# Attention rewritten with transposed projections and row stacks filled by transfers

### What does this kernel compute?

```python
def _L0_attn_ref(hidden_states, w_qkv, w_o):
    B, S, H = hidden_states.shape            # 4, 512, 256
    num_heads = 16
    head_dim = H // num_heads                # 16
    qkv = jnp.einsum('bsh,oh->bso', hidden_states, w_qkv)
    qkv = jnp.transpose(qkv.reshape(B, S, 3, num_heads, head_dim), (2, 0, 3, 1, 4))
    q, k, v = (qkv[0], qkv[1], qkv[2])
    scores = jnp.einsum('bhqd,bhkd->bhqk', q, k) * (1.0 / jnp.sqrt(jnp.float32(head_dim)))
    causal = jnp.tril(jnp.ones((S, S), dtype=bool))
    scores = jnp.where(causal, scores, jnp.finfo(scores.dtype).min)
    probs = jax.nn.softmax(scores, axis=-1)
    attn = jnp.einsum('bhqk,bhkd->bhqd', probs, v)
    attn = jnp.transpose(attn, (0, 2, 1, 3)).reshape(B, S, H)
    return jnp.einsum('bsh,oh->bso', attn, w_o)
...
x = L0_attn_hidden_states                    # (4, 512, 256), float32
x = x + 0.5 * _L0_ffn_ref(_layernorm(x), Wg, w1, w2)      # mixture of 8 experts, 2 of them a token
x = x + _L0_attn_ref(_layernorm(x), w_qkv, w_o)
x = x + 0.5 * _L0_ffn_ref(_layernorm(x), Wg, w1, w2)
```

### What does the change do?

The queries and keys are now projected already turned (weights as the stationary operand, 512 tokens as the moving one), so that the transposes of the stacks and the copies by GpSimd fall away. The high and low parts are written to a staging tile, and 12 transfers within SBUF, 128 KB each, fill the stacks of eight heads. A score matmul contracts over one head's rows alone: the two heads of a pair are two matmuls, on rows 0 to 63 and on rows 64 to 127, into two PSUM banks. The mask is added by two matmuls of 64 rows a head where one of 128 rows did it, and the key scores have no mask matmuls any more. VectorE and ScalarE take two heads an instruction. The work is cut into sixteen units of four heads, whose order on every engine comes from one written list; the row and key scores have two double banks each. The normalization uses GpSimd's power instead of ScalarE's root, and the residual rows stay in SBUF. The query stack's maxima go by two transfers a unit instead of four.

```diff
@@ -90,11 +92,20 @@
         pool.affine_select(self.not_first[:], self.not_first[:], [[0, E], [1, T]], ALU.is_gt, 0.0, base=0,
                            channel_multiplier=0).then_inc(self.filled, 1)
-        pool.affine_select(self.hide_later[:], self.hide_later[:], [[-1, P]], ALU.is_ge, NEG, base=0,
-                           channel_multiplier=1).then_inc(self.filled, 1)
-        pool.affine_select(self.hide_later_t[:], self.hide_later_t[:], [[1, P]], ALU.is_ge, NEG, base=0,
-                           channel_multiplier=-1).then_inc(self.filled, 1)
-        pool.wait_ge(self.filled, 18)
+        HALF_ROWS = P // 2
+        for half in range(2):
+            rows = slice(half * HALF_ROWS, (half + 1) * HALF_ROWS)
+            pool.wait_ge(self.filled, 17 + 6 * half)
+            for part in range(2):
+                at = part * HALF_ROWS
+                pool.affine_select(self.pick[rows, part, :], self.pick[rows, part, :], [[-1, P]], ALU.not_equal, 1.0, base=at,
+                                   channel_multiplier=1).then_inc(self.filled, 1)
+                pool.affine_select(self.hide_half[rows, part, :], self.hide_half[rows, part, :], [[-1, P]], ALU.is_ge, NEG,
+                                   base=at, channel_multiplier=1).then_inc(self.filled, 1)
+                pool.affine_select(self.hide_half_t[rows, part, :], self.hide_half_t[rows, part, :], [[1, P]], ALU.is_ge, NEG,
+                                   base=-at, channel_multiplier=-1).then_inc(self.filled, 1)
+        pool.wait_ge(self.filled, 29)
         pool.sem_inc(self.ready, 1)
...
+    FIRST, LAST = -4, UNITS - 1
+    def step_plan(v):
+        unit, later = 0 <= v < UNITS, 0 <= v + 1 < UNITS
+        work = []
+        b, at = (v + PER_BATCH) // PER_BATCH, v % PER_BATCH
+        if b < BATCH:
+            work = [("rows", b)] if at == 0 else [("values_in", b)] if at == 2 else [("stacks", 2 * b + at // 2)]
+        scores = [("scores", v + 1, n) for n in range(6)] if later else []
+        keys = [("keys", v, p, j) for p in range(2) for j in range(3)] if unit else []
+        turns = [("turns", v if unit else None, head_turn(v))] if unit or head_turn(v) else []
+        outputs = [("outputs", v - 1, v - 2)] if 0 <= v - 1 < UNITS else []
+        project = [("project", (v - 7) // PER_BATCH)] if v >= 7 and v % PER_BATCH == 3 and v < UNITS else []
+        normal = [("normalize", (v + 1) // PER_BATCH + 1)] if v % PER_BATCH == 3 and (v + 1) // PER_BATCH + 1 < BATCH else []
+        if v < -1:
+            return work
+        if v == -1:
+            return normal + work + scores
+        if v % 2 == 0:
+            front = work + turns + scores[:2] + keys[:1]
+            rest = [scores[2:3], keys[1:2], outputs, keys[2:3], scores[3:4], keys[3:4], scores[4:5], keys[4:5], scores[5:6], keys[5:6]]
+            return front + sum(rest, [])
+        front = normal + scores[:1] + turns + scores[1:2] + keys[:1]
+        rest = [scores[2:3], keys[1:2], outputs, keys[2:3], scores[3:4], keys[3:4], scores[4:5], keys[4:5], scores[5:6], work,
+                project, keys[5:6]]
+        return front + sum(rest, [])
+    def head_turn(v):
+        if v >= PER_BATCH and v % 2 == 0:
+            b, k = (v - PER_BATCH) // PER_BATCH, v % PER_BATCH // 2
+            return (b, k) if v < UNITS else None
+        return None
+    PLAN = [("weights", 0), ("normalize", 0), ("weights", 1)]
+    for v in range(FIRST, UNITS):
+        PLAN += step_plan(v)
+    last = BATCH - 1
+    PLAN += [("turns", None, (last, 0)), ("outputs", UNITS - 1, UNITS - 2), ("outputs", None, UNITS - 1),
+             ("turns", None, (last, 1)), ("project", last)]
...
@@ -762,618 +774,476 @@
         def sem(name):
             return enter(nc.semaphore(f"at_{name}"))
+        w_raw = sb("w_raw", [P, 8, D])
         w_hi = sb("w_hi", [P, 16, P], F32R)
         w_lo = sb("w_lo", [P, 16, P], F32R)
+        xn = sb("xn", [P, QT, D])
         xt = sb("xt", [P, 2, DK, SEQ], F32R)
-        row_stack = [sb(f"row_stack{i}", [P, 2, UNIT_HEADS, STACK]) for i in range(2)]
+        pre_hi = sb("pre_hi", [P, 2, SEQ], F32R)
+        pre_lo = sb("pre_lo", [P, 2, SEQ], F32R)
         q_stack = [sb(f"q_stack{i}", [P, PAIRS, SEQ], F32R) for i in range(2)]
-        k_stack = [sb(f"k_stack{i}", [P, 2, PAIRS, SEQ], F32R) for i in range(2)]
-        v_ones = [sb(f"v_ones{i}", [P, QT, UNIT_HEADS, 32]) for i in range(2)]
-        maxima = sb("maxima", [P, QT, 2, PAIRS])
-        minus_max = sb("minus_max", [P, QT, 2, 2, PAIRS])
-        max_t = sb("max_t", [4 * PAIRS, SEQ])
-        xt_all = sb("xt_all", [P, 2, DK, TOK - SEQ], F32R)
-        norm = Norm(nc, enter, enter, "at", x, x, stats)
...
+        minus_half = sb("minus_half", [P, T])
+        ps_front = enter(nc.psum_tensor("at_ps_front", [P, 4, 512], F32))
+        ps_keys = enter(nc.psum_tensor("at_ps_keys", [P, 4, 512], F32))
+        def front_banks(item):
+            n = FRONT_AT[item] % 2
+            return ps_front[:, 2 * n:2 * n + 2, :]
+        def keys_banks(item):
+            n = KEYS_AT[item] % 2
+            return ps_keys[:, 2 * n:2 * n + 2, :]
+        def score_shape(n):
+            qt = (0, 1, 2, 2, 3, 3)[n]
+            return qt, (qt + 1) * P, (n % 2,) if n > 1 else (0, 1)
...
-                             ).then_inc(xt_loaded, 16)
-            def insert_max(b, hh):
-                sp.wait_ge(max_t_ready, 2 * b + hh + 1)
+            def stacks(f):
+                item = ("stacks", f)
+                if f >= 2:
+                    sp.wait_ge(keys_made, KEYS_AT[("keys", 2 * f - 3, 1, 2)] + 1)
+                else:
+                    sp.wait_ge(stacks_ready, 4)
+                sp.wait_ge(hi_done, HI_AT[item] + 1)
+                for to, slots, which in ((q_stack, (0, 1), 0), (k_stack, (0, 2), 1)):
+                    for slot in slots:
+                        for odd in range(2):
+                            row = odd * STACK + slot * HD
+                            sp.dma_start(to[f % 2][row:row + HD, :, :].bitcast(F32),
+                                         pre_hi[odd * STACK:(odd + 1) * STACK, which, :].bitcast(F32)).then_inc(stack_in, 16)
+                sp.wait_ge(front_v, FRONT_V[FRONT_AT[item]])
+                for to, slot, which in ((q_stack, 2, 0), (k_stack, 1, 1)):
+                    for odd in range(2):
+                        row = odd * STACK + slot * HD
+                        sp.dma_start(to[f % 2][row:row + HD, :, :].bitcast(F32),
+                                     pre_lo[odd * STACK:(odd + 1) * STACK, which, :].bitcast(F32)).then_inc(stack_in, 16)
+            def insert_max(v):
+                sp.wait_ge(front_a, FRONT_A[FRONT_AT[TURNS_OF[v]]])
+                first = 2 * (v % 2)
                 for odd in range(2):
-                    for c in range(2):
-                        row = odd * STACK + MAX_ROW + c
-                        sp.dma_start(q_stack[hh][row:row + 1, :, :].bitcast(F32),
-                                     max_t[(2 * odd + c) * PAIRS:(2 * odd + c + 1) * PAIRS, :]).then_inc(max_in, 16)
+                    row = odd * STACK + MAX_ROW
+                    sp.dma_start(q_stack[v // 2 % 2][row:row + 2, first:first + 2, :].bitcast(F32),
+                                 max_t[v % 2][4 * odd:4 * odd + 4, :]).then_inc(max_in, 16)
...
+                                       ALU.mult, ALU.add).then_inc(rows_normed, 1)
+            def clear(v, kt):
+                j = (0, 1, 2, 2)[kt]
+                pool.wait_ge(keys_a, KEYS_A[KEYS_AT[("keys", v, 1, j)]])
+                block_of = probs[v % 2][:, :, KEY_AT[kt]:KEY_AT[kt] + P]
+                pool.affine_select(block_of, block_of, [[0, GROUP], [1, P]], ALU.is_ge, 0.0, base=0,
+                                   channel_multiplier=-1).then_inc(cleared, 1)
+            for item in PLAN:
...
+            def halves(item, hi):
+                act.wait_ge(front_made, FRONT_AT[item] + 1)
+                act.activation(hi, front_banks(item), ACT.Copy).then_inc(hi_done, 1)
...
+            def keys(v, p, j):
+                item = ("keys", v, p, j)
+                first, end = KEY_AT[KEY_STEPS[j][0]], KEY_AT[KEY_STEPS[j][-1] + 1]
+                act.wait_ge(keys_made, KEYS_AT[item] + 1)
+                act.activation(probs[v % 2][:, 2 * p:2 * p + 2, first:end], keys_banks(item)[:, :, 0:end - first], ACT.Exp,
+                               scale=float(HD) ** -0.5).then_inc(keys_a, 1)
...
+            chain = Chain(v_, chained)
+            def low(item, to, hi):
+                v_.wait_ge(hi_done, HI_AT[item] + 1)
+                v_.tensor_tensor(to, front_banks(item), hi.bitcast(F32), ALU.subtract).then_inc(front_v, 1)
...
+            def scores(v, n):
+                item = ("scores", v, n)
+                qt, keys, pairs = score_shape(n)
+                v_.wait_ge(front_made, FRONT_AT[item] + 1)
+                banks = front_banks(item)[:, :, 0:len(pairs) * keys].rearrange("p o (a c) -> p o a c", c=keys)
```

(251 more changed lines are left out.)

566 lines of the change are left out of this document (160 added, 406 removed).

### What does the profiler show before the change?

The page is one execution under the profiler, slowest core; times in us unless marked ns, Lnnn a source line. Parts: engine busy times, 40 slices in busy tenths (PEclk is TensorE's granted clock), DMA queues, the critical chain, the costliest instruction groups (busy, mean ns, idle before and its releaser), DMA issues. The chain is left out here.

```text
span 958.9 us, 16489 instructions
## 1 busy us (share of the span) xinstructions
PE 824.3 (86%) x5884; PEld 723.0 (75%) x5884; DVE 490.9 (51%) x1038; ACT 413.2 (43%) x743; POOL 303.7 (32%) x388
## 2 busy tenths in 40 slices
PE   4459999999997367999999999875469999999996
PEld 2349999999997355677677667542459999999995
DVE  7734534455441586665765675415924543445440
ACT  4014544445442233566465555534024553445531
POOL 1163445444233400211211221110263445544233
PEclk9769999999999589999999999877779999999998
DMA  9043345423422400101101101006054235442312
GB/s 342 9 156 83 78 132 133 112 81 83 109 23 23 153 1 2 45 3 46 46 0 45 45 0 45 3 1 198 1 170 111 77 89 138 123 119 45 97 22 22
DMA packets 52553, 72.15 MB, mean 75 GB/s; under 512 B 6272, under 2 KB 44160, under 8 KB 52480
## 3 DMA queue, kind: packets, MB, share of 16 engines
q1 hardware_dynamic: 37152, 52.71, 16.5%
q0 software_dynamic: 15360, 18.90, 10.6%
HBM read 53.49 MB, written 18.87 MB: 75 GB/s over the span
## 5 line engine op out<-in xcount | busy, mean ns | idle before, releaser
L997 ACT ACTIVATE at_probs<-at_ps_keys 128x896 f32<-128x896 f32 (+1 forms) x128 | 96.0, 759 | 86.8 <-PE at_ps_keys L1286 77.6
L558 DVE SCALAR_TENSOR_TENSOR second_h_lo<-second_ps_h,second_h_hi 128x320 fp32r<-128x320 f32 x128 | 62.0, 491 | 114.5 <-ACT second_h_hi L411 105.1
L558 DVE SCALAR_TENSOR_TENSOR first_h_lo<-first_ps_h,first_h_hi 128x320 fp32r<-128x320 f32 x128 | 62.0, 491 | 114.1 <-ACT first_h_hi L411 107.2
L337 POOL DMA_INDIRECT out_dram<-second_scaled,second_add_now x40 | 68.5, 1714 | 127.3 <-ACT second_scaled L404 125.3
L337 POOL DMA_INDIRECT after_first<-first_scaled,first_add_now x40 | 68.5, 1714 | 127.2 <-ACT first_scaled L404 125.2
L657 PE MATMUL first_ps_o<-first_w_hi,first_h_hi 128*128 128x256 f32 x320 | 91.7, 286 | 0.0
L657 PE MATMUL second_ps_o<-second_w_hi,second_h_hi 128*128 128x256 f32 x320 | 91.7, 286 | 0.0
L657 PE MATMUL second_ps_o<-second_w_lo,second_h_hi 128*128 128x256 f32 x320 | 90.5, 283 | 0.0
L657 PE MATMUL second_ps_o<-second_w_hi,second_h_lo 128*128 128x256 f32 x320 | 90.5, 283 | 0.0
L657 PE MATMUL first_ps_o<-first_w_lo,first_h_hi 128*128 128x256 f32 x320 | 90.5, 283 | 0.0
L657 PE MATMUL first_ps_o<-first_w_hi,first_h_lo 128*128 128x256 f32 x320 | 90.5, 283 | 0.0
(11 more groups left out here) (266 smaller groups left out, 2017.1 us busy)
## 6 DMA issues: line engine op xcount, KB each, us to landing
first_w_raw<-in_L_ffn_w_dram SPq DMA_DIRECT2D x16, 1024.0 KB
second_w_raw<-in_L_ffn_w_dram SPq DMA_DIRECT2D x16, 1024.0 KB
at_xt<-at_xt_all SPq DMA_DIRECT2D x3, 1024.0 KB, 4.8
x<-_attn_hidden_states_dram SPq DMA_DIRECT2D x4, 512.0 KB, 5.8
normed_rows<-first_xn SPq DMA_DIRECT2D x4, 512.0 KB, 6.6
x<-after_first SPq DMA_DIRECT2D x4, 512.0 KB, 7.2
at_x_now<-after_first SPq DMA_DIRECT2D x4, 512.0 KB, 5.3
out_dram<-x SPq DMA_DIRECT2D x4, 512.0 KB, 3.2
```

The lines of the kernel that those rows point to most:

```text
L337: pool.indirect_dma_start(sum_rows, bass.IndirectOffsetOnAxis(ap=add_now[par][:, s:s + 1], axis=0), scaled[par][:, s, :], None, bounds_che ...
L558: v.scalar_tensor_tensor(h_lo[:, f, a * HALF:(a + 1) * HALF], ps_h[:, f % 2, a, 0:HALF], 0.0, h_hi[:, f, a * HALF:(a + 1) * HALF].bitcast( ...
L997: act.activation(probs[h // GROUP][:, h % GROUP, columns], keys_columns(half), ACT.Exp, scale=float(HD) ** -0.5).then_inc(exped, 1)
```

### How fast was the old version?

| what | value |
| --- | --- |
| median of three runs | 962.03 us (957.91 to 962.97) |
| the profiled execution: its time, its span | 960.69 us, 958.9 us |
| TensorE matmul busy over the span | 824.3 us (86%) |
| TensorE weight load | 723.0 us (75%) |
| VectorE, ScalarE, GpSimd busy | 490.9 (51%), 413.2 (43%), 303.7 (32%) us |
| granted TensorE clock, mean | 0.933 of full |
| reload of split, turned rows within SBUF, 1,024 KB (page, part 6) | 4.8 us from issue to landing |
| row-wise first stage of the attention, 320 to 360 us | TensorE busy 25.57 of 40 us at a clock of 0.72 |

### What happened to the run time?

Run time went up by 3.2%.

The changed kernel takes 991.63 us (median of 8 runs, 989.56 to 993.49) against 961.71 us before: 1.0316 times as long, 95% interval 1.0297 to 1.0334. The forecast was 920 us.

A forecast was written before the change was run, and what follows sets the result against it. TensorE was taken to bound the attention: 11.5 us of work plus 2.5 us of waits make 14 us a unit against 16.1, some 34 us saved over 16 units, plus 8 us in the first; 920 us, range 875 to 968.

The forecast's parts named there:

- TensorE sets the pace, and its work falls from 16.1 to about 11.5 us for four heads, by 4.6: Attention's key scores: TensorE is the bound; without transposes and with row halves side by side, 16.1 us falls near 11.5.
- The transfers' waits add 2.5 us a unit: Attention units: waits for transferred maxima and stack transfers add 2.5 us to each unit's TensorE work, making 14 us.
- 1.5 MB of stack transfers at the rate of 1 MB in 4.8 us: Filling the attention stacks: 1.5 MB for two units, set beside an earlier 1 MB that landed in 4.8 us.
- The clock stays full: Attention: unstated assumption; TensorE's work was priced from a window busy 38.88 of 40 us at full clock.
- VectorE and ScalarE need about 10 and 9 us for four heads: Attention units: by present shares about 10 and 9 us, somewhat less with two heads an instruction.
- The first unit is 8 us shorter: First attention unit: shorter by four heads, for an estimated 8 us more saved.
- Slower, 990 us, if row halves do not overlap, masks cost in full and 16-row transfers land late: Strongest way to slower, in attention: a unit takes 18 us and the kernel 990 us; chance of slower 0.13.

### Why was the prediction wrong?

The main cause of the 30 us loss against the kernel before is that TensorE now stands still for transfers into the stacks. With the later transfers of the stacks left out the kernel took 971.5 us instead of 991.6, and with the later ones of the maxima left out as well 951.5, 0.9914 of the kernel before: these transfers cost 40 us and turn a gain of 8 into a loss of 30.

The forecast of 920 us had allowed for about that much: it added 2.5 us of waits for transfers to each of sixteen units, 40 us. The step that failed is the rest of its sum. It took four heads' 11.5 us of TensorE work and 2.5 us of transfer waits for the whole 14 us, and put two terms at nothing: TensorE's work at half clock, and its other waits, those for VectorE above all. It also counted on a first unit shorter by 8 us, which did not come.

| against the kernel before, us for all sixteen units | forecast | measured |
| --- | --- | --- |
| TensorE's work at full clock | -74 | -71.4 |
| waits for transfers | +40 | +35.9 |
| other waits and gaps of TensorE | 0 | +23.9 |
| cost of work at half clock (estimate) | 0 | +41.8 |
| up to the first key score | -8 | +0.3 |
| sum | -42 | +30.5 |

The measured column is worked out from one traced execution of each kernel; the medians differ by 29.9 us.

- *TensorE sets the pace, and its work falls from 16.1 to about 11.5 us for four heads, by 4.6.* Right in size. The stretch from the first to the last key score held 236.6 us of work at full clock before and 165.2 after (both worked out from busy time and granted clock in 2 us windows), 4.5 us less for each of sixteen units. Two score matmuls on separate row halves ran side by side: a pair of 512 columns took 0.24 to 0.32 us up to its masks, a single one of 384 columns 0.26 us before. The Trainium skill, TensorEngine Tiling (Array Packing), Gotcha 1: PSUM Pressure, says that different row tiles write to different PSUM banks; the change gives each half its own, and the pair's 0.24 to 0.32 us agree with it, though no run puts both halves into one bank.
- *The transfers' waits add 2.5 us a unit.* Near in size: 45.4 us of the stretch went to transfers, 25.6 for the stacks and 19.8 for the maxima, against 9.5 us before, so 2.2 us a unit were added. That it came near is in part luck: the forecast read the old wait as 15.1 us, a row that adds the weight load's wait to the matmul's, and it had the length of a fill wrong, as the next step shows.
- *1.5 MB of stack transfers at the rate of 1 MB in 4.8 us.* This makes 7.2 us; it was mis-sized by two: 14.8 us from the first issue to TensorE's restart, at about 125 GB/s with a DMA share of 1.03 to 1.09. They also start late. The high parts lay ready at 476.7 us, the first stack transfer was issued at 481.9, since one queue issues the maxima of the unit first, and these wait for TensorE and ScalarE. All six later fills show this delay, of 4.5 to 6.1 us, and each stopped TensorE, for 4.3 us on average and 5.5 at most. The delay is as long as the stop, but no run issued the stacks ahead of the maxima. The Trainium skill, SBUF — State Buffer, Door 1: the DMA port swizzle, says that bandwidth depends on how many of the 16 ports the partitions reach; by its formula 16 rows reach four, an estimated 109 GB/s of its 435. The measured 125 GB/s lie 15% above that estimate; no run here changed the number of rows, so whether it is the rows that set the rate is not shown.
- *The clock stays full.* This was assumed silently, from a window at 1.00, and is the larger of the terms put at nothing. After the change TensorE had 0.77 of the clock in the stretch, and 98.8 us of its work ran at 1.2 GHz, which costs some 49 us by the estimate, 41.8 more than before. The six stops for the stacks each lead into a low stretch (0.50 from 496 to past 506 us after a stop of 4.5 us), but they are not all that keeps the clock low: with them gone it was still 0.78, with no single wait inside the attention longer than 3.2 us. The Trainium skill, TensorE: Matmul & The Clock Gate, HAM oscillation — how this bites in real kernels, tells of a kernel whose waits for transfers throttle TensorE in every step; the trace agrees with that in the stops for the stacks, and the run without stack transfers adds that removing the longest stops need not help.
- *VectorE and ScalarE need about 10 and 9 us for four heads.* Their sums fit in the unit (some 8 and 7 us after the change), but from that nothing was set down for TensorE's waits on their single answers, and these come late. Other waits and gaps of TensorE rose from 3.3 to 27.2 us in the stretch, and to about 41 us when the transfers were left out (14.2 of them for the negative maxima on VectorE).
- *A low clock costs time.* Shown, but not for its full price. Useless matmuls in the two waits for transfers raised the clock to 0.94 and took 12 to 15 us off, where the estimate was 36: part went into filler that outlasted the waits, part into 8.6 us more of other waits. With the transfers left out, filler ahead of another wait took off 8 us more (951.5 to 943.6).
- *The first unit is 8 us shorter.* Wrong: the first key score starts at 377.0 us against 376.7. The front of four heads is shorter (TensorE is busy 27.59 us from 320 to 377 us instead of 37.07), but TensorE waits 10.6 us in it for the first stacks (up to 361.4 us).
- *Slower, 990 us, if row halves do not overlap, masks cost in full and 16-row transfers land late.* The time was met, but by chance: of its three reasons only the late transfers came true, and the clock and the other waits, which it did not name, made up the rest.

What stays open is how much of the half clock's 49 us a schedule without stops would bring back; the runs got back 8 to 15.

### What carries over to other kernels?

A change that takes work from the busiest engine is worth only what its new waits leave: here 71 us of TensorE work went and the kernel became 30 us slower. A sum of an engine's work and its transfer waits is a whole schedule only if the clock stays and no other engine's answer comes late; give both a term of their own. Before work moves from an engine to transfers, price them at their own shape (here 12 pieces into 16 rows each took 14.8 us where 7.2 were expected) and from the moment when the queue can issue them (here some 5 us after the data lay ready), and see whether one step of the schedule holds that. Where TensorE is no longer the engine that never waits, read its granted clock as well as its busy share, and count the work done at half clock twice.

### What was not expected of the hardware?

Twelve transfers within SBUF, each into 16 rows, moved about 125 GB/s with the DMA engines' share at 1.06, where one over all rows had moved 1,024 KB in 4.8 us. And with the stack transfers left out TensorE's clock still stood at half in about 45% of the stretch (0.78 on average), with single waits of 3.2 us at most, while filler in the waits, though useless, shortened the kernel with all its transfers.
